# Row maxima added by VectorE on the way out of PSUM, expert tiles weighed out of PSUM, and eight expert buffers

### What is the reference?

```python
# x: (2, 1024, 256); H = 16 heads, D = 128 + 64 (rope), E = 32 experts, I = 96, top 8
xn = layernorm(x)
q = concat(q_latent @ wq_nope, rope(q_latent @ wq_rope))     # q_latent = xn @ wq_down
k = concat(kv_latent @ wk_nope, rope(kv_latent @ wk_rope))   # kv_latent = xn @ wkv_down
probs = softmax(where(causal, q @ k.T / sqrt(D), min))
attn = (probs @ (kv_latent @ wv_up)) @ wo
w = scatter(softmax(top_k(xn @ gate_w.T, 8)))                # per token, 32 weights
h = silu(xn @ w_gate[e]) * (xn @ w_up[e]) * w[:, e]
out = x + attn + sum_e h @ w_down[e]
```

### What was edited?

DVE adds the negated maxima while it moves a unit of scores from PSUM to SBUF (`below_maximum`), ACT then exponentiates in SBUF. For that the maxima are spread to all partitions by four products with an identity (`spread_maxima`) and copied once. The mask stays on TensorE as one product of 64 columns for each key tile. DVE's second product of an expert tile goes to PSUM and is weighed out of it. ACT instead of DVE copies the full latent queries. Expert tiles have eight load buffers for six and four hidden buffers for three; pair 0 has two tiles for three, pair 4 three for two, and 18 tiles are split for 17. Orders change around it, those of the start above all.

```diff
-SLOTS = 6
+SLOTS = 8
...
-HBUF = 3
-IN_PAIR = [[4, 5, 6], [7, 8, 9], [10, 11, 12], [13, 14, 15], [16, None, 17], [18, None, 19], [20, None, 21], [22, 23, None]]
+HBUF = 4
+IN_PAIR = [[4, None, 5], [6, 7, 8], [9, 10, 11], [12, 13, 14], [15, 16, 17], [18, None, 19], [20, None, 21], [22, 23, None]]
...
-        aux, auxm = sb("aux", [P, P], F32R), sb("auxm", [P, PACKED], F32R)
+        aux, blocks, identr = sb("aux", [P, P], F32R), sb("blocks", [P, 2, STEP], F32R), sb("identr", [P, P], F32R)
...
-        nm = sb("nm", [P, 3, 2])
+        nm, nmr, nmrow = sb("nm", [P, 3, 2]), sb("nmr", [P, 2, 2], F32R), sb("nmrow", [P, 2, QN])
...
+            def spread_maxima(n):
 
                 pe.wait_ge(nm_done, n + 1)
                 to = take(n, "MT")
+                if n == 0:
+                    pe.wait_ge(mask_set, 1)
                 for e in range(2):
                     for tile in range(QT):
                         at = e * QN + tile * P
-                        mm = nc.tensor.transpose(to[0:1, at:at + P], nm[:, tile, e:e + 1], ident[:, :])
+                        mm = nc.tensor.matmul(to[:, at:at + P], nmr[:, tile, e:e + 1].broadcast_to([P, P]), identr[:, :], start=e == 0 and tile == 0, stop=True, skip_group_check=True)
                 mm.then_inc(mt_ready, 1)
 
             def scores(p, u):
                     pe.wait_ge(ql_full, 2 * p + 2)
                 if U == 0:
                     pe.wait_ge(lat_copied, 6)
+                    pe.wait_ge(aux_set, 1)
+                    pe.wait_ge(mask_set, 3)
                 if U == 1:
                     pe.wait_ge(gated, 2)
-                ge(pe, exp_done, U - 1)
-                at = 0
-                for kt in UNITS[u]:
+                ge(pe, below, U - 1)
+                to, starts = ps_s[U % 2], [KOFF[kt] - UOFF[u] for kt in UNITS[u]]
+                for kt, at in zip(UNITS[u], starts):
+                    diagonal = to[:, at:at + WIDE[kt]].rearrange("p (e q) -> p e q", e=2)[:, :, 0:STEP]
+                    nc.tensor.matmul(diagonal, aux[:, :], blocks[:, :, :], start=at == 0, stop=False, skip_group_check=True)
+                for kt, at in zip(UNITS[u], starts):
                     keys_of, own, w = slice(kt * P, (kt + 1) * P), slice(STEP * kt, QN), WIDE[kt] // 2
                     for e in range(2):
-                        nc.tensor.matmul(ps_s[U % 2][:, at:at + w], kf[b][:, e, keys_of], qf[b][:, e, own], start=at == 0, stop=False, skip_group_check=True)
-                        at += w
-                if U == 0:
-                    pe.wait_ge(aux_set, 1)
-                    pe.wait_ge(mask_set, 2 * KT)
-                pe.wait_ge(mrow_done, KT * p + sum(len(unit) for unit in UNITS[:u + 1]))
-                nc.tensor.matmul(ps_s[U % 2][:, 0:at], aux[:, :], auxm[:, UOFF[u]:UOFF[u] + at], start=False, stop=True, skip_group_check=True).then_inc(st_ready, 1)
+                        mm = nc.tensor.matmul(to[:, at + e * w:at + (e + 1) * w], kf[b][:, e, keys_of], qf[b][:, e, own], start=False, stop=True, skip_group_check=True)
+                mm.then_inc(st_ready, 1)
 
...
-                    pe.wait_ge(gated, IT)
+                    pe.wait_ge(h_done, IT)
...
                     pe.wait_ge(w_rows, 1)
                 elif t == 2:
                     pe.wait_ge(taken, 3)
+                elif t <= len(BEFORE):
+                    pe.wait_ge(gated, 1 if t == 3 else t)
                 else:
-                    ge(pe, gated, 1 if t == 3 else t)
+                    pe.wait_ge(h_done, t)
                 gu = GU_BANK.get(t, ps_gu)
                 if t in SPLIT:
                     pe.wait_ge(x_lo, 1)
...
-            keep_busy(8)
+            keep_busy(3)
             for u in range(2):
                 maxima(0, u)
             gate_up(3)
-            for u in range(2, 4):
+            for u in range(2, NMAX):
                 maxima(0, u)
-            down(0)
-            for u in range(4, NMAX):
-                maxima(0, u)
-            down(1)
             fold_a(1)
-            turn_maxima(0)
+            scores(0, 0)
+            scores(0, 1)
+            spread_maxima(0)
+            for t in range(2):
+                down(t)
             early = BEFORE[2:]
             for p in range(PAIRS):
                 n, more = p + 1, p + 1 < PAIRS
                 a, b, c = IN_PAIR[p]
-                scores(p, 0)
                 if p > 0:
+                    scores(p, 0)
                     if more:
                         keys(n)
                     project_out(p - 1)
                     gate_up(a)
-                scores(p, 1)
+                    scores(p, 1)
                 if p == 0:
                     keys(n)
                 if more:
...
+                        maxima(n, 2)
                         values(p)
-                        for u in range(2, 4):
+                        for u in range(3, NMAX):
                             maxima(n, u)
                         gate_up(c)
-                        for u in range(4, NMAX):
-                            maxima(n, u)
...
 
                 act.wait_ge(mt_ready, n + 1)
-                if n == 0:
-                    act.wait_ge(filled, 2)
-                row = side(n, "MT")[0][0:1, :].rearrange("p (e q) -> p e q", e=2)
-                for kt in PACK_ORDER:
-                    nc.scalar.activation(auxm[0:1, KOFF[kt]:KOFF[kt] + WIDE[kt]].rearrange("p (e q) -> p e q", e=2), row[:, :, STEP * kt:QN], ACT.Copy).then_inc(mrow_done, 1)
+                ge(act, below, NU * n)
+                nc.scalar.activation(nmrow[:, :, :].rearrange("p e q -> p (e q)"), side(n, "MT")[0][:, :], ACT.Copy).then_inc(mrow_done, 1)
 
             def exponent(p, u):
-                U = NU * p + u
-                act.wait_ge(st_ready, U + 1)
-                ge(act, val_done, p)
-                ge(act, added, KT * p)
-                nc.scalar.activation(prob[:, UOFF[u]:UOFF[u] + UWIDE[u]], ps_s[U % 2][:, 0:UWIDE[u]], ACT.Exp).then_inc(exp_done, 1)
+                act.wait_ge(below, NU * p + u + 1)
+                part = slice(UOFF[u], UOFF[u] + UWIDE[u])
+                nc.scalar.activation(prob[:, part], prob[:, part], ACT.Exp).then_inc(exp_done, 1)
 
             def tokens_high():
...
                     half_tanh(a)
                 exponent(p, 1)
-                exponent(p, 2)
+                if more:
+                    keys_hi(n, 0)
                 if p == 0:
                     half_tanh(a)
                     tokens_high()
-                weights_high(a + 2)
                 if more:
-                    keys_hi(n, 0)
+                    queries_latent_hi(n)
                     queries_rope_hi(n)
-                    queries_latent_hi(n)
-                exponent(p, 3)
                 if b is not None:
                     half_tanh(b)
+                exponent(p, 2)
+                if more:
+                    queries_latent_full(n)
+                exponent(p, 3)
+                weights_high(a + 2)
                 exponent(p, 4)
                 take_fold_b(p)
...
                     nc.vector.tensor_tensor(qf[n % 2][HALF[e], e, :], ps[HALF[e], 0:QN], qsin[HALF[e], :], ALU.add).then_inc(q_sum, 1)
 
-            def queries_latent_full(n):
-                dve.wait_ge(ql_hi, 2 * n + 2)
-                ps = side(n, "QL")[0]
-                for e in range(2):
-                    rows = HALF[1 - e]
-                    nc.vector.tensor_copy(qf[n % 2][rows, e, :], ps[rows, 0:QN]).then_inc(ql_full, 1)
-
...
-                nc.vector.tensor_tensor(nm[:, 1, :], nm[:, 1, :], nm[:, 2, :], ALU.min).then_inc(nm_done, 1)
+                ge(dve, mt_ready, n)
+                nc.vector.tensor_tensor(nmr[:, :, :], nm[:, 0:2, :], nm[:, 0:3:2, :], ALU.min).then_inc(nm_done, 1)
+
+            def below_maximum(p, u):
+
+                U = NU * p + u
+                dve.wait_ge(st_ready, U + 1)
+                if u == 0:
+                    dve.wait_ge(mrow_done, p + 1)
+                    ge(dve, val_done, p)
+                    ge(dve, added, KT * p)
+                for kt in UNITS[u]:
+                    part, at = slice(KOFF[kt], KOFF[kt] + WIDE[kt]), KOFF[kt] - UOFF[u]
+                    as_heads = lambda ap: ap.rearrange("p (e q) -> p e q", e=2)
+                    op = nc.vector.tensor_tensor(as_heads(prob[:, part]), as_heads(ps_s[U % 2][:, at:at + WIDE[kt]]), nmrow[:, :, STEP * kt:QN], ALU.add)
+                op.then_inc(below, 1)
 
             def invert_sums(p):
...
 
             def hidden(t):
-                gate(t)
-                weigh(t)
+
+                h, gu = hf[t % HBUF], GU_BANK.get(t, ps_gu)
+                up = gu[:, QN:2 * QN]
+                dve.wait_ge(tanh_done, t + 1)
+                ge(dve, down_done, t - HBUF + 1)
+                nc.vector.scalar_tensor_tensor(h[:, :], th[t % 2][:, :], 1.0, gu[:, 0:QN], ALU.add, ALU.mult).then_inc(silu_done, 1)
+                for k, (start, _) in enumerate(ROUTED):
```

(66 more changed lines are left out.)

### What does the profiler show before the change?

How to read it: one execution, slowest core, us unless ns; L and a number is a source line. 1 busy time by engine, 2 the same in 40 slices (tenths; PEclk the granted TensorE clock), 3 DMA queues, 4 the chain that set the end, 5 groups by cost and what they waited for, 6 DMA issues and landing times.

```text
span 212.3 us, 4161 instructions; the slowest of 8 cores (208.1 to 212.3 us)
## 1 busy us (share of the span) xinstructions
PE 201.4 (95%) x1413; PEld 170.2 (80%) x1413; DVE 146.8 (69%) x391; ACT 111.4 (52%) x257; POOL 143.4 (68%) x166
## 2 busy tenths in 40 slices
PE   2989995999999999999999999999999999999994
PEld 2767783789778988799779977996899779877973
DVE  1889974596759854994589448955885699565234
ACT  2157483165546556647554863684548464737320
POOL 6414681039982998589877988598879858982540
PEclk9999999699999999999999999999999999999999
DMA  6999518999902168203850485038505300000001
GB/s 135 244 305 329 188 53 257 237 236 281 363 27 77 10 135 271 77 0 101 210 181 5 111 178 202 2 99 125 195 0 167 96 0 3 2 0 3 2 0 49
DMA packets 13269, 26.29 MB, mean 124 GB/s; under 512 B 1824, under 2 KB 7744, under 8 KB 13248
## 3 DMA queue, kind: packets, MB, share of 16 engines
q1 hardware_dynamic: 13104, 25.96, 44.0%
q10 hardware_dynamic: 144, 0.07, 0.1%
HBM read 24.67 MB, written 0.29 MB: 118 GB/s over the span
## 4 chain that ended last, share of the span: by engine, by line
PE 84%; DMA 7%; DVE 5%; SPq 1%; ACT 1%; issue 1%; DVEq 0%
PE ps_s L399 17%; PE ps_y L504 10%; PE ps_v L413 7%; PE ps_m L371 6%; PE ps_s L405 5%; PE ps_gu L489 4%; PE ps_m L457 4%; PE ps_gu L488 4%; PE ps_gu L490 4%; PE ps_m L324 3%; PE ps_y L464 3%; DMA routing<-wT_scratch 3%; PE ps_gu L496 2%; DMA wT_scratch<-on 2%; DMA routing<-in_xk 2%; PE ps_v L420 2%
## 5 line engine op out<-in xcount | busy, mean ns | idle before, releaser
L879 DVE CUSTOM_DVE_ANT_0 ps_m<-ps_m,dmask 128x512 f32<-128x512 f32 x48 | 32.3, 715 | 20.3 <-PE ps_m L371 20.3
L399 PE MATMUL ps_s<-qf,kf 128*128 128x256 f32 (+7 forms) x256 | 42.4, 303 | 0.0
L1097 POOL TENSOR_TENSOR kf<-kcos,ksin 64x512 f32<-64x512 f32 x30 | 39.0, 1299 | 3.3
L1093 POOL TENSOR_TENSOR ksin<-ksin,sink 128x512 f32<-128x512 f32 x15 | 19.5, 1300 | 27.0 <-DVE ksin L825 26.4
L1114 POOL TENSOR_TENSOR psum<-psum,prob 128x384 f32<-128x384 f32 (+5 forms) x48 | 31.9, 664 | 8.0 <-ACT prob L686 1.5
L399 PEld LDWEIGHTS ps_s<-qf,kf 128*128 128x128 f32 x256 | 36.5, 190 | 0.9
L686 ACT ACTIVATE prob<-ps_s 128x512 f32<-128x512 f32 (+2 forms) x40 | 21.4, 546 | 16.2 <-PE ps_s L405 16.2
L504 PE MATMUL ps_y<-raw,hf 128*128 128x256 f32 x96 | 25.6, 393 | 2.6 <-DVE hf L929 2.6
L704 ACT ACTIVATE th<-ps_gu 128x256 f32<-128x256 f32 x22 | 8.5, 385 | 30.0 <-PE ps_gu L490 23.9
L504 PEld LDWEIGHTS ps_y<-raw,hf 128*128 128x128 f32 x96 | 18.4, 195 | 5.6 <-DVE hf L929 3.7
L1069 POOL TENSOR_TENSOR wlo<-raw,whi 128x512 fp32r<-128x512 f32 x17 | 21.4, 1274 | 1.3 <-ACT whi L698 1.0
(11 more groups left out here) (155 smaller groups left out, 418.2 us busy)
## 6 DMA issues: line engine op xcount, KB each, us to landing
raw<-in_e SPq DMA_DIRECT2D x24, 384.0 KB, 6.7
raw_a<-in_a SPq DMA_DIRECT2D x8, 512.0 KB, 8.2
raw_b<-in_b SPq DMA_DIRECT2D x8, 480.0 KB, 7.0
routing<-wT_scratch SPq DMA_DIRECT2D x4, 192.0 KB, 6.1
routing<-wT_scratch SPq DMA_DIRECT2D x12, 64.0 KB, 4.2
routing<-wT_scratch SPq DMA_DIRECT2D x8, 96.0 KB, 4.3
routing<-in_xk SPq DMA_DIRECT2D x2, 256.0 KB, 3.8
routing<-in_xk SPq DMA_DIRECT2D x1, 512.0 KB, 8.0
```

The source lines that it names most:

```text
L399: nc.tensor.matmul(ps_s[U % 2][:, at:at + w], kf[b][:, e, keys_of], qf[b][:, e, own], start=at == 0, stop=False, skip_group_check=True)
L879: nc.vector.tensor_tensor_reduce(out=s_ps[:, :], in0=s_ps[:, :], in1=bias, scale=-1.0, scalar=-MASKED, op0=ALU.add, op1=ALU.min, accum_out ...
L1097: nc.gpsimd.tensor_tensor(kf[n % 2][HALF[e], e, cols], kcos[HALF[e], cols], ksin[HALF[e], cols], ALU.add).then_inc(k_sum, 1)
```

### What were the times without the change?

| what | before |
|---|---|
| time, median of 3 runs (lowest to highest) | 213.92 us (211.88 to 215.26) |
| time of the profiled execution | 214.09 us |
| its span, slowest core | 212.3 us (cores 208.1 to 212.3) |
| PE busy | 201.4 us, 95% |
| DVE busy | 146.8 us, 69% |
| ACT busy | 111.4 us, 52% |
| POOL busy | 143.4 us, 68% |
| chain that ended last | PE 84%, DMA 7%, DVE 5% |
| added product, line 405 | 5% of the chain, 40 instructions |
| PE in 53 to 190 us | 136.91 us busy of 137, at full clock |
| DVE in 70 to 190 us | 13.62 to 15.39 us busy of every 20 |

### What was expected?

The prediction took TensorE, busy 95% of the span, to bound the kernel. It summed 213.9 - 4 (product swap) - 0.3 (one more split tile) - 2.5 (start) + 1.5 (DVE's order) to 208 us, range 202 to 214.

### Did it help?

Slower: a run takes 4.8% more time than it did.

| what | before | after |
|---|---|---|
| time, median (lowest to highest) | 213.85 us (211.88 to 215.26, 4 runs) | 224.01 us (223.47 to 225.27, 4 runs) |
| ratio after to before | | 1.0482, 95% interval 1.0434 to 1.0529 |
| profiled execution, span of its slowest core | 214.09 us, 212.3 us | 224.31 us, 222.5 us |
| PE, DVE, ACT, POOL busy | 201.4, 146.8, 111.4, 143.4 us | 205.8, 163.4, 103.5, 138.5 us |
| chain that ended last | PE 84%, DMA 7%, DVE 5% | PE 65%, DMA 10%, DVE 11% |

The kernel is 4.8% slower, where 3% faster was forecast. Some executions of every kernel here show a lower granted clock on several cores throughout, and the ratios leave them out, among them two of the four with two loads moved (243.93 us, the one that its trace comes from, and 240.24 us). First the lines of the changed kernel that answer to the earlier trace rows: DVE's groups by line and form.

A forecast was written before the change was run, and what follows sets the result against it.

The forecast's parts named there:

- 2 to 3 us gained: At the start: second maxima, fold and first scores no longer wait behind the 5.42 us routing-weights load, 2 to 3 us gained.
- net 3 to 5 us gained: On TensorE: 40 wide added products, about 10 us, give way to 64 products of 64 columns, together 5 to 7 us.
- the forecast's 0.08 to 0.11: On TensorE: the price in us put on each of the 64 new products of 64 columns.
- I give back 1 to 2 us: On DVE: the adding fits, but in its fixed order maxima and rotations come later and PE waits, 1 to 2 us lost.
- the forecast's 2.5 us more: On DVE: net added load of some 2.5 us a pair, on 15 to 16 us busy.
- the 20 to 21 us: The length of a pair that the forecast set against DVE's load to say that it still fits.
- The rival named: Full DVE: each pair loses over 1 us on scores or maxima, giving 215 us; slower by over 2% had chance 0.10.

### Why was the prediction wrong?

Forecast were 208 us (202 to 214) for 213.9; measured were 224.0. The main cause of the loss: TensorE waits for four copies of latent keys within SBUF at the second pair's maxima, 0.9 to 5.9 us by core, and behind the wait it runs at half clock on seven of the eight cores. With the copies issued right behind the first routing loads, and nothing else moved, the kernel took 218.2 us, 1.0154 of the kernel before for 1.0482. Six cores had a mean granted clock of 1.000 then, and two had short falls (0.991 and 0.992), one of them behind a wait of 2.0 us for value weights.

- **The chain at the start.** The forecast had the first scores moved ahead of the routing weights' load and gained 2 to 3 us. That was right in kind: the first spread of maxima to all partitions came at 36.9 us on the slowest core for 41.2, and about 1.5 us sooner in the median of the cores. But it stopped there and didn't ask what TensorE would run into next. The copies' landing is set by SyncE's queue, not by TensorE. On the core that set the time the last copy was issued at 39.99 us and landed at 56.1, and TensorE had nothing to do from about 50.4. Three parts of the change add up: the start is earlier, the first pair has one tile less, and two more expert loads of 384 KB stand ahead of the copies. In the mean of the cores TensorE was there 2.4 us sooner than before (50.9 us for 53.3), and the last copy landed 3.2 us later (54.1 for 51.0). The tile wasn't tried by itself. With six load buffers in the changed kernel for eight the copies landed at 52.8 us in the mean and all cores still waited, 1.5 to 3.3 us (222.0 us). With eight buffers in the kernel before, four cores waited and it took 215.9 us. The step that failed is "2 to 3 us gained", and ahead of it the silence on the six to eight buffers: loads in flight were never placed against the transfers that something waits for. The Trainium skill, "DMA: Bandwidth & Descriptors", "Queues, rings and completion order", says that each DMA engine consumes a queue's descriptors in ring order. The runs agree: issued behind the expert tiles the last copy landed at 51.7 to 56.2 us by core, issued ahead of them at 38.4 to 41.9.
- **The clock.** Not in the forecast at all. After its 5.9 us wait the engine worked about 8 us at a granted clock of 0.50 to 0.53 of 2.4 GHz. With the two expert loads behind the copies and DVE's old order, a core without a wait had 23.0 us in the first pair, one with a wait of 1.0 us had 26.1, one with 5.0 had 29.3. In the changed kernel 1.8 to 2.6 us came on top of the wait wherever the clock fell. It doesn't fall behind each wait: the changed kernel's eighth core waited 0.9 us and kept the clock.
- **The products on TensorE, "net 3 to 5 us gained" by their swap.** Mis-sized. The wide products that add maxima and mask to the scores were 1.23 us a pair of the chain, and the mask products that replace them are 0.53, or 0.07 each, under the forecast's 0.08 to 0.11. But the score products beside them went from 4.49 to 4.89 us, so that 0.30 us a pair is left, 2.4 us in all, and the new order of maxima and values takes 0.36 a pair back (1.79 for 1.58 and 2.17 for 2.02 us). A three-tile pair whose chain is PE alone takes 22.5 us where it took 22.2. The gain on TensorE, on which the sum rested, is nil. That maxima and values grew by their new places was read from the chain; it wasn't tried by itself. One more mistake is the same in kind: one tile moved from the first pair to the fifth. The fifth grew from 20.4 to 22.5 us, and the first, with that tile gone and no wait for copies, fell only from 23.4 to 23.0, as DVE's weighing (0.7 us), value weights or the ACT copy ahead of them (0.6 and more) and POOL's sums (0.3 to 0.6) then held TensorE up. This too was read from traces alone.
- **DVE, "I give back 1 to 2 us" for the adding that it takes over.** Its load was right: 18.4 us busy in a three-tile pair of 23.0 for 15.8 in one of 22.2, the forecast's 2.5 us more. But the 20 to 21 us that it set against this load is the length of a two-tile pair, and a three-tile pair took 22.2. The weighing out of PSUM came down from a mean of 576 ns to 424 as forecast, and that gain was six slow instructions of 24 (476 to 1416 ns) beside GpSimd. With the old order the chain of such a pair was TensorE's from end to end, so fullness cost nothing there; the order had. In the changed kernel the third tile is weighed ahead of the inverse of the sums and the fold's low part, and key products wait for the bank that the fold frees. With the copies issued early, the old order there took the kernel from 218.2 to 215.5 us, 2.7 us, more than the 1 to 2 put down for all of DVE.
- **The end.** Not in the forecast: from the last spread to the end the slowest core took 22.2 us for 20.6. The last pair's probabilities go from scores through DVE, ACT and POOL's sums before TensorE can go on, one engine more than before, and TensorE waited 1.0 us for those sums there. This was read from the trace, and not tried.
- **The rival named.** The way to the slower side was a DVE so full that scores and maxima wait, 215 us. Slower was right and the main reason wrong: the wait for copies is not DVE's, and of DVE's part the order was the cause that a run showed.

The rest adds up. With the copies early and DVE's old order the kernel takes 1.0029 of the kernel before (0.9988 to 1.0070): on the slowest core the start gives 3.3 us, and the pairs with the moved tile and the end take 3.9. Against that kernel the late copies make 3.3 of the 4.8 per cent, and DVE's order 1.2.

### What carries over to other kernels?

When a change lets an engine arrive earlier, or starts loads earlier, list every transfer still in flight there with its issue and landing, and compare with the new arrival: a gain at one wait is worth only as much as the slack at the next. Price a TensorE wait with the clock that may fall behind it, not by itself: here 0 to 2.6 us more. In an in-order engine, what another engine waits for goes ahead of what nobody waits for yet; and a replacement product is priced with its neighbours: here the score products took back 0.40 of the 0.70 us a pair that the swap saved.

### What did the runs show of the hardware?

- On one core a wait of 1.0 us for the copies was enough for the clock to fall to 0.50: its first pair took 26.1 us for 23.0. TensorE had been busy 2.26 of 3.00 and 1.13 of 2.10 us just ahead. Other cores kept a mean of 1.000 behind waits of 0.9 us (the changed kernel) and 1.5 us (six buffers). In the kernel before with eight buffers a core that had been busy 4.00 of 4.00 us waited 1.9 us and kept the clock behind it, so the length of the wait alone doesn't decide.
- Copies within SBUF, 256 KB each, took 11.2 and 13.6 us in the median from issue to landing behind the expert tiles and value weights, the last 16.1. Issued right behind the first routing loads, they took 6.0 and 7.4 us in the median.
- A rounded product of 64 columns that repeats the stationary matrix of the one ahead of it costs 0.07 us of the chain in the mean of a pair's eight (0.03 to 0.08, 0.25 for three), where an eighth of the 0.23 us of 512 columns would be 0.03. The scores of each unit behind them are 0.07 to 0.09 us longer too.
- Adding out of PSUM into SBUF on DVE costs 682 ns for 512 columns and 214 for 64, a slope of about 1.04 ns a column.
- Weighing 256 columns on DVE with both operands in SBUF took 421 to 430 ns in 18 of 24 cases and 476 to 1416 in six, all six beside instructions of GpSimd. Seven others beside GpSimd took 424 to 430, so that alone doesn't decide. With one operand in PSUM all 20 took 423 or 424 ns.
